# Test-time learner: new order of work in each engine, output in two groups, and normed outputs added with a scale

**Profiler page.** The page is one execution under the profiler, slowest core; times in us unless marked ns, Lnnn a source line. Parts: engine busy times, 40 slices in busy tenths (PEclk is TensorE's granted clock), DMA queues, the critical chain, the costliest instruction groups (busy, mean ns, idle before and its releaser), DMA issues. The chain is left out here.

```text
span 2025.3 us, 25712 instructions
## 1 busy us (share of the span) xinstructions
PE 1571.3 (78%) x8391; PEld 819.8 (40%) x8391; DVE 1230.9 (61%) x2842; ACT 1047.7 (52%) x2065; POOL 800.1 (40%) x1506
## 2 busy tenths in 40 slices
PE   2799999992648885083773496289999999899997
PEld 1133333320436564072663364123333333367775
DVE  3688888874734323003756752778888888444553
ACT  2377777774433333033663322147777777654543
POOL 3455555415343333606734277614444431011220
PEclk9699999996755555586765699579999999999999
DMA  4122222200000002200003323211111111100000
GB/s 117 65 66 66 66 66 66 66 14 1 1 1 1 1 1 71 73 22 16 4 1 85 96 39 36 83 49 60 59 62 58 62 64 56 45 1 11 11 12 11
DMA packets 84969, 85.16 MB, mean 42 GB/s; under 512 B 35942, under 2 KB 67536, under 8 KB 84708
## 3 DMA queue, kind: packets, MB, share of 16 engines
q1 hardware_dynamic: 73914, 75.14, 11.6%
q0 software_dynamic: 7680, 6.06, 1.9%
q10 hardware_dynamic: 3242, 2.32, 0.4%
HBM read 59.76 MB, written 25.17 MB: 42 GB/s over the span
## 5 line engine op out<-in xcount | busy, mean ns | idle before, releaser
L937 DVE TENSOR_REDUCE arena<-psum 128x2 f32<-128x1024 f32 x512 | 601.9, 1217 | 103.3 <-PE psum L730 98.2
L842 ACT ACTIVATE arena<-psum 128x512 f32<-128x512 f32 x1024 | 553.6, 595 | 138.4 <-PE psum L743 129.7
L730 PE MATMUL psum<-arena 72*128 72x512 bf16 x1024 | 287.2, 396 | 45.5 <-DMA arena<-L_k_parts 16.7
L743 PE MATMUL psum<-arena 99*128 99x512 bf16 x1024 | 311.3, 385 | 12.5 <-issue 6.8
L753 PE MATMUL psum<-arena 128*32 128x512 f32 x2048 | 274.0, 607 | 3.1 <-ACT arena L842 1.9
L743 PEld LDWEIGHTS psum<-arena 99*128 99x128 bf16 x1024 | 74.4, 98 | 289.7 <-ACT arena L842 226.0
L2488 ACT ACTIVATE arena<-arena 128x128 f32<-128x128 f32 x272 | 111.3, 481 | 133.3 <-POOL arena L2465 116.5
L730 PEld LDWEIGHTS psum<-arena 72*128 72x128 bf16 x1024 | 95.0, 98 | 188.2 <-DVE arena L937 29.0
L2459 POOL TENSOR_SCALAR arena<-arena 128x4 f32<-128x4 f32 x112 | 29.6, 264 | 352.1 <-DVE arena L2453 346.5
L2450 DVE BATCH_NORM_STATS2 arena<-arena 128x6 f32<-128x128 f32 x448 | 96.7, 278 | 76.3 <-PEq L101 21.4
L636 POOL TENSOR_TENSOR arena<-arena 128x16 bf16<-128x16 f32 x64 | 14.1, 221 | 294.4 <-DVE arena L937 222.0
(11 more groups left out here) (434 smaller groups left out, 2517.7 us busy)
## 6 DMA issues: line engine op xcount, KB each, us to landing
arena<-L_q_parts SPq DMA_DIRECT2D x192, 96.0 KB
arena<-L_k_parts SPq DMA_DIRECT2D x180, 96.0 KB
L_q_parts<-arena SPq DMA_DIRECT2D x16, 384.0 KB, 3.4
L_k_parts<-arena SPq DMA_DIRECT2D x16, 384.0 KB, 3.3
arena<-in_L_ffn_w SPq DMA_DIRECT2D x1, 2048.0 KB
ec_result<-arena SPq DMA_DIRECT2D x1, 2048.0 KB, 9.7
arena<-in_L_ffn_fc2s SPq DMA_DIRECT2D x1, 2048.0 KB, 16.4
ec_normed<-arena SPq DMA_DIRECT2D x2, 1024.0 KB, 7.3
```

The lines of the kernel that those rows point to most:

```text
L730: last = nc.tensor.matmul(bank[:, 512 * h:512 * h + 512], columns(q9[0:QK_ROWS], i, m // 2, 128 * (2 * (m % 2) + h), 128), columns(k9[0:QK ...
L743: nc.tensor.matmul(acts.bank(name), columns(k9[0:ROWS], i, g, 128 * k, 128), columns(q9[0:ROWS], i, g, 0, 512), start=True, stop=True).the ...
L842: nc.scalar.activation(prob[:, k % 2, g, :], acts.bank(name), ACT.Exp, scale=scale).then_inc(act_taken, 1)
L937: nc.vector.tensor_reduce(neg_max[:, i % 2, 2 * m:2 * m + 2], maxes.bank(("max", i, m)).rearrange("p (h t) -> p h t", h=2), axis=AX.X, op= ...
```

**Old kernel.**

- time, median of 3 runs: 2026.28 us (2024.84 to 2030.18)
- profiled execution, its own time: 2027.0 us
- its span: 2025.3 us
- mean granted TensorE clock: 0.834
- TensorE busy over the span: 1571.3 us (78%)
- VectorE busy: 1230.9 us (61%)
- ScalarE busy: 1047.7 us (52%)
- GpSimd busy: 800.1 us (40%)

**Reference program.**

```python
def _recon(params, z):
    W1, b1, W2, b2 = params                       # hidden size 32
    h = jax.nn.gelu(z @ W1.T + b1, approximate=False)
    return z + h @ W2.T + b2
def loss_fn(params, z, y):
    return jnp.mean((_recon(params, z) - y) ** 2)
def step(params, x):                              # x: (512, 128), one of 8 batches
    z, y = x @ t_k.T, x @ t_v.T
    grads = jax.grad(loss_fn)(params, z, y)
    new_params = tree_map(lambda p, g: p - 1e-3 * g, params, grads)
    return new_params, _recon(new_params, x @ t_q.T)
_, outs = jax.lax.scan(step, (W1, b1, W2, b2), in_seq)
```

**Change tried.** The recurrence starts in the third round and there are 14 rounds. VectorE adds the outputs to x with the norm's scale alone (`LayerNorm.add`, a multiply and add for each tile); the shift, which is one number for each token, does not change the norm that follows, so the shifts are summed apart in `c.late` and added to x in the last stage, as the shifts of the third layer already were. The output's token part and its hidden part are two groups of matmuls at different places of TensorE's queue. The slope of GELU takes one reciprocal, and one ScalarE copy brings both sums of the gradient out of PSUM. The orders of the five queues change.

```diff
-    a_sq, a_off, a_safe, gel, th, low, inv, phi, high, dens = (c.take(128) for _ in range(10))
+    a_sq, a_off, a_safe, gel, th, low, inv, dens = (c.take(128) for _ in range(8))
...
-    d_sum, g_sum = c.take(HID), c.take(HID)
-    nh_sum, hh_sum = c.take(HID + 1), c.take(HID + 1)
+    d_sum, gn_sum, hh_sum = c.take(HID), c.take(2 * HID + 1), c.take(HID + 1)
+    nh_sum, g_sum = gn_sum[:, 0:HID + 1], gn_sum[:, HID + 1:2 * HID + 1]
...
-    nh_g, nh, g, hh, g_w2 = p_w[:, 0:65], p_w[:, 0:33], p_w[:, 33:65], p_w[0:33, 65:98], p_w[:, 128:161]
+    nh_g, hh, g_w2 = p_w[:, 0:65], p_w[0:33, 65:98], p_w[:, 128:161]
...
-    ROUNDS = B + 11
+    ROUNDS = B + 6
...
             def query(b):
                 pe.wait_ge(moved, b + 1)
+                pe.wait_ge(hq_done, b)
                 nc.tensor.matmul(p_q[0:HID, :], q_map, c.nT[:, b, 1:S + 1], start=True, stop=True).then_inc(q_made, 1)
...
 
             def first_step(b):
-                pe.wait_ge(g_done, b + 1)
...
             def second_gradient(b):
-                pe.wait_ge(nh_done, b + 1)
+                pe.wait_ge(gn_done, b + 1)
...
-            def output(b):
-                if b >= 1:
-                    pe.wait_ge(o_done, b)
+            def output_of_tokens(b):
+                pe.wait_ge(o_done, b)
+                for k in range(TPB):
+                    nc.tensor.matmul(p_o[:, 128 * k:128 * k + 128], tile_T(b, k), c.wT[:, T_Q, :], start=(k == 0), stop=True,
+                                     skip_group_check=True)
+
+            def output_of_hidden(b):
+                pe.wait_ge(hq_done, b + 1)
                 pe.wait_ge(y_done, 3 * b + 3)
                 for k in range(TPB):
-                    nc.tensor.matmul(p_o[:, 128 * k:128 * k + 128], tile_T(b, k), c.wT[:, T_Q, :], start=True, stop=False)
-                    if k == 0:
-                        pe.wait_ge(hq_done, b + 1)
                     last = nc.tensor.matmul(p_o[:, 128 * k:128 * k + 128], hqT[0:HID + 1, 128 * k:128 * k + 128],
-                                            w2T[0:HID + 1, :], start=False, stop=True)
+                                            w2T[0:HID + 1, :], start=False, stop=True, skip_group_check=True)
                 last.then_inc(o_made, 1)
...
             pe.wait_ge(ones_set, 3)
             for i in range(ROUNDS):
-                b = i - 4
+                b = i - 2
                 if inside(b):
                     hidden(b)
                 if inside(b - 1):
@@ -1318,26 +1322,26 @@
                 if inside(b):
                     hidden_gradient(b)
                     hidden_products(b)
+                if inside(b - 1):
+                    output_of_hidden(b - 1)
+                if inside(b):
                     gradients(b)
-                    first_step(b)
-                if inside(b - 1):
-                    output(b - 1)
-                if inside(b):
                     bias_gradient(b)
                     second_gradient(b)
-                if inside(i - 3):
-                    pe.wait_ge(copied2, i - 3)
-                    if i >= 10:
-                        pe.wait_ge(copied3, i - 9)
-                    turn(i - 3, of_x2.normed, turned2)
+                    first_step(b)
+                    second_maps(b)
+                if inside(i - 1):
+                    if i >= 6:
+                        pe.wait_ge(copied3, i - 5)
+                    turn(i - 1, of_x2.normed, turned2)
                 if inside(b):
-                    second_maps(b)
-                if inside(i - 9):
-                    pe.wait_ge(copied3, i - 9)
-                    pe.wait_ge(copied2, min(B, i - 2))
-                    turn(i - 9, of_x3.normed, turned3)
-                if inside(i - 10):
-                    gate_of(i - 10)
+                    output_of_tokens(b)
+                if inside(i - 5):
+                    pe.wait_ge(copied2, min(B, i))
+                    pe.wait_ge(copied3, i - 5)
+                    turn(i - 5, of_x3.normed, turned3)
+                if inside(i - 6):
+                    gate_of(i - 6)
...
                 nc.scalar.activation(a_sq, a, ACT.Square).then_inc(sq_done, 1)
                 act.wait_ge(sq_done, b + 1)
                 nc.scalar.activation(th, a_sq, ACT.Tanh, scale=0.25).then_inc(th_done, 1)
+                act.wait_ge(safe_done, b + 1)
+                nc.scalar.activation(gel, a_safe, ACT.Gelu).then_inc(gel_done, 1)
                 nc.scalar.activation(h_one[:, :, 0:HID], by_tile(a), ACT.Gelu).then_inc(h_done, 1)
                 act.wait_ge(aT_made, b + 1)
                 if b >= 1:
                     act.wait_ge(b_moved, 2 * b)
                 nc.scalar.activation(hT[0:HID, :], p_aT[0:HID, :], ACT.Gelu, bias=b1_col[0:HID, :]).then_inc(hT_done, 1)
-                act.wait_ge(safe_done, b + 1)
-                nc.scalar.activation(gel, a_safe, ACT.Gelu).then_inc(gel_done, 1)
...
             def products(b):
                 act.wait_ge(hh_made, b + 1)
                 nc.scalar.activation(hh_sum[0:HID + 1, :], hh, ACT.Copy).then_inc(hh_done, 1)
+
+            def sums(b):
                 act.wait_ge(g_made, b + 1)
-                act.wait_ge(g_done, b + 1)
-                nc.scalar.activation(nh_sum, nh, ACT.Copy).then_inc(nh_done, 1)
+                nc.scalar.activation(gn_sum, nh_g, ACT.Copy).then_inc(gn_done, 1)
...
             for i in range(ROUNDS):
-                b = i - 4
+                b = i - 2
                 if inside(b):
                     hidden(b)
-                if inside(i - 1):
-                    of_o2.apply(act, c.o, c.o, i - 1)
                 if inside(b - 1):
                     query(b - 1)
                 if inside(b):
                     products(b)
-                if inside(i - 3):
-                    of_x2.apply(act, c.n, c.x, i - 3)
-                    copy_tokens(i - 3, turned2, copied2)
-                if inside(i - 7):
-                    of_o3.apply(act, c.o, c.o, i - 7)
+                if inside(i - 1):
+                    of_x2.apply(act, c.n, c.x, i - 1)
+                if inside(b - 1):
+                    output(b - 1)
+                if inside(b):
+                    sums(b)
+                if inside(i - 5):
+                    of_x3.apply(act, c.n, c.x, i - 5)
                 if inside(b):
                     second_maps(b)
-                if inside(i - 9):
-                    of_x3.apply(act, c.n, c.x, i - 9)
-                    copy_tokens(i - 9, turned3, copied3)
-                if inside(b - 1):
-                    output(b - 1)
+                if inside(i - 1):
+                    copy_tokens(i - 1, turned2, copied2)
+                if inside(i - 5):
+                    copy_tokens(i - 5, turned3, copied3)
...
-            def add(b, normed, signal):
-                pool.wait_ge(normed, TPB * (b + 1))
-                nc.gpsimd.tensor_tensor(batch_rows(c.x, b), batch_rows(c.x, b), batch_rows(c.o, b), ALU.add).then_inc(signal, 1)
...
                 ch.next(nc.gpsimd.tensor_scalar(low, th, -0.3989422804014327, 0.3989422804014327, ALU.mult, ALU.add))
-                nc.gpsimd.tensor_tensor(low, low, a, ALU.mult).then_inc(low_done, 1)
+                ch.next(nc.gpsimd.tensor_tensor(low, low, a, ALU.mult))
+                pool.wait_ge(safe_done, b + 1)
+                nc.gpsimd.tensor_tensor(low, low, a_safe, ALU.mult).then_inc(low_done, 1)
 
             for i in range(ROUNDS):
-                if inside(i - 4):
-                    hidden(i - 4)
-                if inside(i - 1):
-                    add(i - 1, of_o2.normed, summed2)
+                if inside(i - 2):
+                    hidden(i - 2)
                 if inside(i):
                     of_o2.factors(pool, i)
-                if inside(i - 2):
-                    of_x2.factors(pool, i - 2)
-                if inside(i - 7):
-                    add(i - 7, of_o3.normed, summed3)
-                if inside(i - 6):
-                    of_o3.factors(pool, i - 6)
-                if inside(i - 8):
-                    of_x3.factors(pool, i - 8)
+                    of_x2.factors(pool, i)
+                if inside(i - 3):
+                    of_o3.factors(pool, i - 3)
+                if inside(i - 4):
+                    of_x3.factors(pool, i - 4)
+            pool.wait_ge(of_o2.factors_done, B)
+            pool.wait_ge(of_o3.factors_done, B)
+            nc.gpsimd.tensor_tensor(c.late, of_o2.shift, of_o3.shift, ALU.add).then_inc(late_summed, 1)
...
             def slopes(b):
                 dve.wait_ge(safe_done, b + 1)
-                ch.mark(nc.vector.reciprocal(inv, a_safe))
                 dve.wait_ge(th_done, b + 1)
-                ch.next(nc.vector.tensor_scalar(high, th, 1.0, None, ALU.add))
-                ch.mark(nc.vector.reciprocal(dens, high))
+                ch.next(stt(dens, th, 1.0, a_safe, op0=ALU.add, op1=ALU.mult))
+                ch.mark(nc.vector.reciprocal(inv, dens))
```

(47 more changed lines are left out.)

**After the run.** New time over old: 0.9725, so faster.

The kernel after takes 1969.8 us (median of 4 runs, 1969.2 to 1974.3) against 2026.4 us before: ratio 0.9725, 95% interval 0.9712 to 0.9737, 56.6 us less. It is faster, and by more than the 38 us that were forecast; the time lies 1.2 us under the range. The profiled execution after took 1970.4 us, span 1968.5 us, mean clock 0.847 (0.834 before).

A forecast was written before the change was run, and what follows sets the result against it. TensorE's in-order queue, busy 18.6 of 22.0 us a round, was taken as nearly the bound of the learner's recurrence. Rounds 18 us, start 7.5 and end 12.7 less sum to 38 us less: 1988 us, range 1971 to 2003.

The forecast's parts named there:

- each half of the output: Learner's rounds: half the output, priced at 2.9 us, goes where TensorE waits for the slopes, the other half behind the weight update.
- The rounds: Learner's stage, first batch to last: 136.6 instead of 154.4 us, 18 us less.
- The shorter start: Start of the learner's stage: with adds on VectorE the first hidden pass starts near 579 us, 7.5 us less.
- The end: Last batch's start to last gate: 41 instead of 53.7 us without spare rounds and GpSimd's adds, 12.7 us less.
- The clock: Learner's rounds: TensorE busy 18.6 of 22.0 us at a granted clock of 0.58; no gain from a clock change counted.
- Placing the token group behind the weight update: Learner's rounds: half the output moved there covers ScalarE's copies, for which the hidden pass waits 1.76 us.
- Fewer reciprocals: Slope of GELU in the learner's rounds: the change halves the reciprocals; no separate size given.

**Why the forecast had the direction right and the gain too small.**

**The main cause.** The learner's output was eight matmuls whose weights had 128 and 33 rows in turn. Each change of kind cost TensorE a wait of 0.22 us before the weight load, so the output took 5.8 us of every 22 us round, inside the recurrence. As two groups it takes about 4 us, at the same clock (0.55 over seven rounds, 0.56 before). This alone, in the kernel before and at the old place, took 12 us off (2012.4 us). In the kernel after, the output put back into one woven group cost 27 us (1997.0 instead of 1969.8 us), and ending only the weaving, at that same place, won 23 us back (1973.5 us), or 28 us by the ratios to the kernel before that ran beside each (0.9855 and 0.9715). So about half of the 56.6 us comes from no longer weaving the two kinds, in part through a higher clock: at that place TensorE was busy 18.3 us less in seven rounds (119.0 against 137.3), some 11 us of it in the output's own passes, the rest in passes that did not move, at a clock of 0.58 in place of 0.52. Most of the other half comes from the ends of the stage: 18.6 us, and 7.0 us from seven rounds, in the trace of the kernel with the woven output put back.

**The step that failed.** The forecast counted each half of the output at 2.9 us, half of the 5.8 us that the woven one took, as if the cost of a matmul did not depend on its neighbour in the queue. In the trace after, 13 halves in the seven rounds between the first and the last hidden pass take 23.5 us, 1.8 us each, not 37.7 us. At the lower clock a group takes about 2.0 us, so some 11.7 of the 14.2 us are the grouping and the rest the clock (an estimate from the 4.0 us of two groups at the old place). The rounds took 121.8 us where 136.6 were counted, 14.8 us less. That this is so close to 14.2 us is in part chance, as two other misses about cancelled. The hidden pass and the two passes of 512 columns, at a higher clock, were busy 26.2 us in the rounds, not 37.0 as before. And TensorE still waited 14.2 us there (24.3 before), while the count leaves it about 4 us, if its passes are otherwise as before (an estimate: 24.3, less the 17.8 us that the rounds were to get shorter, less 2.9 for the half output that the window holds more). The trace before held the sign of the price: an idle time of 0.22 us ahead of the weight loads in that stretch, put down to no other engine, and missing inside the gradients' eight passes with one kind of weights (L1261).

```profile
676.04 1.10 PEld L1261 LDWEIGHTS psum<-arena 128*128 128x128 f32 x8 [1.44 <-issue]
...
679.95 0.50 PEld L1291 LDWEIGHTS psum<-arena 128*128 128x128 f32 x2 [0.22 <-issue]
680.67 0.50 PEld L1294 LDWEIGHTS psum<-arena 33*128 33x128 f32 x2 [0.23 <-issue]
```

**It is the kind of weights, not PSUM.** With token and hidden matmuls in turn, but never two in a row on the same columns of PSUM, the kernel before took 2027.2 us (ratio 1.0010, 0.9998 to 1.0023), and the output 5.8 us. The Trainium skill's "TensorE: Matmul & The Clock Gate" (Step-by-step: what each phase is for) says of the time of a weight load that the "row count K doesn't matter here". Inside a group the trace of the kernel before with its output in two groups agrees: eight loads of 128 rows took 1.83 us, eight of 33 rows 1.78 us. The cost is in going from one to the other. That the number of rows does it, and no other difference of the two kinds, is not isolated by a run, but the rows fit: in the kernel after, the loads of the token group and of the hidden pass behind it, on other tensors but all with 128 rows, show no wait, and the gradients' load behind the 33 rows of the hidden group waits 0.22 us at the lower clock. Where the matmuls have only 33 columns, the load behind such a change starts 0.06 us after the end of the load ahead of it, so the price also depends on the matmuls.

**The shorter start was right.** The forecast put the first hidden pass 7.5 us earlier; from the first statistics of the stage it came 7.6 us earlier. In the trace VectorE's scaled adds do not wait for ScalarE to apply the norm, and two spare rounds are gone; no run took these apart. **The end was undersized**: from the last hidden pass to the last gate 53.8 us became 35.9, where 41 were forecast. Three groups of the output stand in that stretch and were busy for 5.6 us, where 2.9 us each make 8.7, and the clock was higher (0.62 against 0.53); how the 5 us divide was not measured.

**The clock was left out.** The forecast took the rounds' lower clock as given. It rose from 0.56 to 0.65 over the seven rounds, and the hidden pass went to 275 ns a matmul (median), against 421 ns. With the weaving put back the clock was 0.52, although TensorE counted as busy for 137.3 of 147.4 us. With the old slope, which leaves TensorE's queue as it is, it was 0.62 and the hidden pass 344 ns (median), and the kernel took the same time. The Trainium skill's "TensorE: Matmul & The Clock Gate" (What's actually happening) says that "the default state is throttled, and activity releases the throttle"; one pair of runs here goes that way: with the token group left out the clock was 0.53, nearly all at the lower level of 1.2 GHz, where with it it was 0.65, and the kernel took 1971.7 us with that work left out, no less than with it. The pair with and without the weaving goes the other way by busy time: 0.52 at 137.3 us of 147.4, 0.65 at 107.7 us of 121.8. No run held the clock, so what raised it is not shown.

**Placing the token group behind the weight update** was forecast to cover ScalarE's copies. The wait before the hidden passes behind the first did go, from 0.6 to 1.8 us at five of seven to none. But with both groups ahead of the gradients it stayed, at 0.7 us, only at three of seven, and the kernel took 1973.5 us (ratio 0.9715, 0.9691 to 0.9740), so this placing is worth nothing that can be told from zero here.

**Fewer reciprocals** were listed among the gains with no term of their own. With the old slope of two reciprocals the kernel took 1971.3 us (ratio 0.9743, 0.9710 to 0.9777), not to be told from 1969.8; its rows show, in the round looked at, the product of the slope ready 2.1 us before the gradients could start.

**Where the change still waits.** In the four rounds from the fourth on, ScalarE waits 9.4 us in all for GpSimd, which has the factors of three norms to finish before the next batch and starts them late, after 6.3 to 8.6 us of waiting for VectorE's statistics; TensorE waits 9.3 us for ScalarE behind it (1.4 to 1.5 us of such waiting also stand in the second and third round). That is read from the trace; no run took it away.

**What to carry to other kernels.**

Before pricing a moved stretch by its old duration, look at what each instruction waited for there: a small idle time ahead of every weight load, released by no engine, can be a price of the neighbourhood that does not move along; here it was 0.22 us of 0.72. Keep matmuls with the same number of weight rows together where accumulation in PSUM allows any order. Where TensorE runs at its lower clock for much of a stretch, work in its queue can be free, as the token group was here; leaving it out in a run shows whether it is.

**What the hardware showed unexpectedly.**

A pair of passes with 128 columns cost 0.72 us when weights of 128 and 33 rows alternated, and about 0.50 us in a group of one kind, both at the lower clock. Leaving out eight TensorE groups of 1.7 to 1.9 us each from a queue that was busy for 88% of its rounds did not shorten the kernel: the granted clock fell from 0.65 to 0.53, and TensorE was busy for 114.4 us in seven rounds in place of 107.7, so its other passes took 18 to 20 us more.
